# Quantised weights transposed by DMA instead of by TensorE, and a new order of the work, in a one-core adaLN block

**Profile.** How to read it: one execution, slowest core, us unless ns; L and a number is a source line. 1 busy time by engine, 2 the same in 40 slices (tenths; PEclk the granted TensorE clock), 3 DMA queues, 4 the chain that set the end, 5 groups by cost and what they waited for, 6 DMA issues and landing times.

```text
span 115.6 us, 2247 instructions
## 1 busy us (share of the span) xinstructions
PE 107.8 (93%) x708; PEld 94.0 (81%) x708; DVE 95.5 (83%) x250; ACT 77.4 (67%) x192; POOL 55.0 (48%) x73
## 2 busy tenths in 40 slices
PE   0599999999999998999999999999999999999980
PEld 0598897878888996989998878787788779999970
DVE  0394899999998999999989999989999868368541
ACT  1401669998699975798699888786997899400000
POOL 6060607009359821897075646934634196934000
PEclk9999999999999999999999999999999999999999
DMA  3899968920130000000000000000000200002222
GB/s 118 291 292 402 410 237 268 297 57 0 24 69 0 6 0 0 0 6 0 3 0 0 3 0 6 0 3 1 0 0 0 91 6 0 0 0 91 99 91 91
DMA packets 5288, 8.55 MB, mean 74 GB/s; under 512 B 1430, under 2 KB 2716, under 8 KB 5276
## 3 DMA queue, kind: packets, MB, share of 16 engines
q1 hardware_dynamic: 4992, 7.87, 20.5%
q10 hardware_dynamic: 284, 0.53, 1.4%
HBM read 7.35 MB, written 1.05 MB: 73 GB/s over the span
## 4 chain that ended last, share of the span: by engine, by line
PE 57%; DVE 1%; issue 0%
PE bank L1411 26%; PE bank L1431 13%; PE bank L1353 11%; PE bank L1399 3%; PE bank L1252 2%; PE bank L1379 2%; PE bank L1420 1%; DVE y L1014 0%; DVE x L1019 0%; PE bank L1273 0%; DVE mv L938 0%
## 5 line engine op out<-in xcount | busy, mean ns | idle before, releaser
L1411 PE MATMUL bank<-hhi,wguT 128*128 128x512 f32 x64 | 26.1, 407 | 0.0
L442 POOL TENSOR_TENSOR acc<-acc,sq 128x512 f32<-128x512 f32 x14 | 18.4, 1316 | 14.8 <-ACT sq L622 14.4
L1411 PE MATMUL bank<-hlo,wguT 128*128 128x512 f32 x64 | 25.2, 394 | 0.0
L436 POOL TENSOR_TENSOR hlo<-h,hhi 128x512 fp32r<-128x512 f32 x6 | 7.6, 1286 | 17.3 <-ACT hhi L530 10.1
L1431 PE MATMUL bank<-wprT,ghi 128*128 128x256 f32 x64 | 15.5, 284 | 0.0
L1431 PE MATMUL bank<-wprT,glo 128*128 128x256 f32 x64 | 15.4, 283 | 0.0
L1411 PEld LDWEIGHTS bank<-hhi,wguT 128*128 128x128 f32 x64 | 12.0, 188 | 3.1 <-ACT sg L610 0.4
L1411 PEld LDWEIGHTS bank<-hlo,wguT 128*128 128x128 f32 x64 | 12.1, 188 | 2.3
L993 DVE TENSOR_TENSOR bank<-bank,sg 128x512 f32<-128x512 f32 x16 | 11.0, 690 | 1.9 <-ACT sg L610 1.6
L1431 PEld LDWEIGHTS bank<-wprT,glo 128*128 128x128 f32 x64 | 12.3, 192 | 0.0
L1431 PEld LDWEIGHTS bank<-wprT,ghi 128*128 128x128 f32 x64 | 12.3, 192 | 0.0
(11 more groups left out here) (138 smaller groups left out, 282.3 us busy)
## 6 DMA issues: line engine op xcount, KB each, us to landing
raw<-in_L_ffn_w_gate_up SPq DMA_DIRECT2D x4, 512.0 KB, 7.9
x<-in_L_attn_hidden_states SPq DMA_DIRECT2D x4, 256.0 KB, 4.8
raw<-in_L_ffn_w_proj SPq DMA_DIRECT2D x2, 512.0 KB, 5.1
out<-x SPq DMA_DIRECT2D x4, 256.0 KB, 2.0
wqkv<-in_L_attn_w_qkv SPq DMA_DIRECT2D x3, 256.0 KB, 5.9
wmod<-in_L_wmod SPq DMA_DIRECT2D x1, 768.0 KB, 7.4
wmod<-in_L_wmod ACTq DMA_DIRECT2D x1, 512.0 KB, 5.7
wmod<-in_L_wmod SPq DMA_DIRECT2D x1, 256.0 KB, 6.2
```

Source lines behind the costliest of these rows:

```text
L436: pool.tensor_tensor(hlo[:, dc, use % B, :], h32[:, dc, :], hhi[:, dc, use % B, :].bitcast(F32), ALU.subtract).then_inc(s_lo[use], 1)
L442: pool.tensor_tensor(acc[:, b, :], acc[:, b, :], sq[:, u % NSQ, :], ALU.add).then_inc(s_acc, 1)
L1411: ins = pe.matmul(ps[:, :], wguT[:, c + (0 if name == "gate" else PR_CHUNKS), dc, t, :], half[:, dc, b, :], start=(dc == 0 and h == 0), st ...
```

**Timings so far.**

| what | value |
|---|---|
| time, median of 3 runs | 116.82 us (116.66 to 117.41) |
| profiled execution | 117.4 us, span in the profile 115.6 us |
| TensorE busy (matmuls) | 107.8 us, 93% of the span, 708 instructions |
| VectorE busy | 95.5 us, 83% |
| ScalarE busy | 77.4 us, 67% |
| GpSimd busy | 55.0 us, 48% |
| granted TensorE clock | full in all 40 slices |
| share of the chain that ended last | gate and up products (L1411) 26%, outputs (L1431) 13%, scores, values and context (L1353) 11%, weight transposes (L1399) 3% |

**Computes.**

```python
mod = (silu(c) @ wmod).reshape(2, 6, 1, 256)          # c: 2 x 256
sa, ca, ga, sb, cb, gb = mod[:, 0], ..., mod[:, 5]     # ga, gb: kept away from 0
h = layernorm(x) * (1 + ca) + sa                       # x: 2 x 512 x 256
q, k, v = split(h @ w_qkv.T + b_qkv)
x = x + ga * (softmax(q @ k.T / 16) @ v @ w_out.T + b_out)
h = layernorm(x) * (1 + cb) + sb
def ternary_quant(w):                                  # groups of 64 in a row, bf16
    scale = mean(|w|) of the group
    w_hat = clip(round(w / scale), -1, 1) * scale
    return w + (w_hat - w)
gate, up = split(h @ ternary_quant(w_gate_up).T)       # w_gate_up: 2048 x 256
hn = rms_norm(silu(gate) * up)
x = x + gb * (hn @ ternary_quant(w_proj).T)            # w_proj: 256 x 1024
```

**Patch.** The transposes of the six chunks leave TensorE. SyncE issues for each a DMA that transposes a 128 x 1024 chunk in bf16 from `diff` in SBUF to `wTb` in SBUF, and ScalarE copies from there; the gate and up weights are loaded with rows laid out so that the blocks come out in the same order. The row `c` is loaded first and alone on ScalarE's queue, the modulation weights behind it and the biases last; `c` gets its own small transpose. The dummy products are 15, all at the head, where they were 12 in three places (8 at the head, 2 and 2 in the middle). The lists of all five engines and the banks are in a new order.

```diff
+        wTb = sb("wTb", [P, 2, CH // P, P], BF16)
-            gu_v = wgu_d.rearrange("(c p t) d -> c p (t d)", p=P, t=CT)
+            gu_v = wgu_d.rearrange("(c t p) d -> c p t d", p=P, t=CT)
...
+            def transpose_w(k):
+                sp.wait_ge(s_diff, k + 1)
+                if k >= 2:
+                    sp.wait_ge(s_wT, 2 * (k - 2) + 2)
+                sp.dma_start_transpose(wTb[:, k % 2, :, :], diff[:, k % NDIFF, :]).then_inc(d_wT[k], 16)
...
             load_x(0, 0)
             load_x(0, 1)
+            load_x(1, 0)
+            load_out()
+            load_modulation(1)
             load_query_key()
-            load_x(1, 0)
-            load_modulation(1)
-            load_out()
             load_x(1, 1)
             load_value()
             load_w(0)
             load_w(1)
             load_w(2)
             load_w(3)
+            load_modulation(2)
             load_w(4)
-            load_modulation(2)
             load_w(5)
             spread_bias()
+            transpose_w(0)
+            transpose_w(1)
             spread_gate()
-            store(0)
...
+            transpose_w(2)
+            transpose_w(3)
+            transpose_w(4)
+            transpose_w(5)
+            store(0, 2)
...
             def w_t(k, half):
                 c = QORDER[k]
-                ps = written(act, "wT", k, half)
+                act.wait_ge(d_wT[k], 16)
                 if c < GU_CHUNKS:
-                    dst = wguT[:, c, half, :, :].rearrange("p t h -> p (t h)")
-                    ins = act.activation(dst, ps[:, :], ACT.Copy)
+                    src = wTb[:, k % 2, half:CH // P:2, :]
+                    ins = act.activation(wguT[:, c, half, :, :], src, ACT.Copy)
                 else:
                     oc = c - GU_CHUNKS
-                    ins = act.activation(wprT[:, half * CT:(half + 1) * CT, oc * P:(oc + 1) * P],
-                                         ps.rearrange("p (h o) -> p h o", h=CT), ACT.Copy)
+                    src = wTb[:, k % 2, half * CT:(half + 1) * CT, :]
+                    ins = act.activation(wprT[:, half * CT:(half + 1) * CT, oc * P:(oc + 1) * P], src, ACT.Copy)
                 ins.then_inc(s_wT, 1)
...
+            load_c()
+            load_modulation(0)
             load_rows()
-            load_modulation(0)
...
                 elif step == 4:
                     dve.wait_ge(s_scaleB, k + 1)
                     if k >= NDIFF:
-                        written(dve, "wT", k - NDIFF, 1)
+                        dve.wait_ge(d_wT[k - NDIFF], 16)
...
-            def w_t(k, half):
-                c = QORDER[k]
-                pe.wait_ge(s_diff, k + 1)
-                ps = take("wT", k, half)
-                for t in range(CT):
-                    cols_t = slice(t * D + half * P, t * D + (half + 1) * P) if c < GU_CHUNKS \
-                        else slice(half * P * CT + t, (half + 1) * P * CT, CT)
-                    dst = ps[:, t * P:(t + 1) * P]
-                    ins = pe.matmul(dst, diff[:, k % NDIFF, cols_t], identb[:, :], start=True, stop=True)
-                done(ins, "wT", k, half)
...
+            warm(6)
+            c_columns()
+            warm(4)
+            warm(5)
+            modulation("modA", SA, 4, P)
+            wo_t()
+            modulation_t("modAT", 0, P)
+            modulation("modG", GA, 2, P)
             columns()
-            warm(5)
-            warm(3)
-            modulation("modA", SA, 4, P)
             z_t("zT", 0, 0)
-            modulation_t("modAT", 0, P)
+            z_t("zT", 0, 1)
+            modulation_t("modGT", 1, P)
             query_key(0)
             query_key(1)
```

More of the change, by code:

```diff
@@ L109, in build @@
         ident = sb("ident", [P, P])
-        identb = sb("identb", [P, P], BF16)
         ones = sb("ones", [P, P])
-        rows = sb("rows", [6, D])
-        cols = sb("cols_sb", [P, 2, DC, 6])
+        crow = sb("crow", [B, D])
+        rows = sb("rows", [4, D])
+        ccols = sb("ccols_sb", [P, DC, B])
+        cols = sb("cols_sb", [P, 2, DC, 4])
         ec = sb("ec", [P, 2, B])
@@ L265, in build @@
         s_wT = sem("s_wT")
+        d_wT = [sem(f"d_wT{k}") for k in range(NCH)]
         s_sg = sem("s_sg")
@@ L354, in spread_gate, with store @@
                 broadcast(gbc, s_gbc, gb_d, d_gbs, gbB, d_gb)
-            def store(n):
-                sp.wait_ge(s_out, n + 2)
+            def store(n, count):
+                sp.wait_ge(s_out, n + count)
                 b, i = n // TB, n % TB
-                sp.dma_start(out_v[b, :, i * D:(i + 2) * D],
-                             x[:, n:n + 2, :].rearrange("p i d -> p (i d)")).then_inc(d_out, 16)
+                sp.dma_start(out_v[b, :, i * D:(i + count) * D],
+                             x[:, n:n + count, :].rearrange("p i d -> p (i d)")).then_inc(d_out, 16)
             load_x(0, 0)
             load_x(0, 1)
+            load_x(1, 0)
+            load_out()
+            load_modulation(1)
             load_query_key()
-            load_x(1, 0)
-            load_modulation(1)
-            load_out()
             load_x(1, 1)
@@ L373, in _ @@
             load_w(3)
+            load_modulation(2)
             load_w(4)
-            load_modulation(2)
             load_w(5)
             spread_bias()
+            transpose_w(0)
+            transpose_w(1)
             spread_gate()
-            store(0)
[L380 to L383, removed]
+            transpose_w(2)
[3 more added lines that the diff above has]
+            store(0, 2)
+            store(2, 2)
+            store(4, 2)
+            store(6, 2)
+            sp.wait_ge(d_out, 16 * 4)
         @block.gpsimd
@@ L498, in _, with load_c @@
         def _(act):
+            def load_c():
+                act.dma_start(crow[:, :], c_d).then_inc(d_c, 16)
             def load_rows():
[L500 to L502 removed]
+                act.dma_start(rows[0:3, :], bqkv_d.rearrange("(r d) -> r d", r=3)).then_inc(d_rows, 16)
+                act.dma_start(rows[3:4, :], bout_d.rearrange("(r d) -> r d", r=1)).then_inc(d_rows, 16)
             def load_modulation(part):
@@ L654, in _ @@
+            v_hi(2)
             exponentials(0)
             exponentials(1)
-            v_hi(1)
-            t_hi(1, 0)
[L658 to L664, removed]
+            magnitudes(3, 1)
+            spread_scales(2)
+            exponentials(2)
+            v_hi(3)
+            prob_t(0)
+            v_hi(4)
+            t_hi(1, 0)
             prob_t(1)
             t_hi(1, 1)
-            exponentials(2)
@@ L668, in _ @@
-            magnitudes(3, 1)
+            magnitudes(4, 0)
+            v_hi(5)
             prob_t(2)
-            v_hi(5)
+            v_hi(6)
             exponentials(3)
-            magnitudes(4, 0)
-            v_hi(6)
+            magnitudes(4, 1)
             prob_t(3)
+            v_hi(7)
+            cast(5)
+            spread_scales(3)
             exponentials(4)
-            spread_scales(3)
+            exponentials(5)
+            w_t(0, 0)
+            w_t(0, 1)
             prob_t(4)
-            exponentials(5)
@@ L693, in _ @@
             prob_t(7)
-            w_t(2, 0)
-            silu(0)
-            silu(1)
             square(0)
             w_t(2, 1)
+            silu(1)
+            spread_scales(4)
+            square(1)
+            silu(2)
             product_hi(0)
-            spread_scales(4)
-            silu(2)
-            square(1)
             w_t(3, 0)
+            silu(3)
+            w_t(3, 1)
+            square(2)
             product_hi(1)
-            w_t(3, 1)
-            silu(3)
-            square(2)
+            silu(4)
@@ L708, in _ @@
+            spread_scales(5)
             product_hi(2)
-            silu(4)
+            silu(5)
+            input_chunk("z2T", 1, 0)
+            input_chunk("z2T", 1, 1)
+            silu(6)
+            silu(7)
             square(3)
-            silu(5)
+            product_hi(3)
             square(4)
[L713 to L716, removed]
             product_hi(4)
-            silu(7)
             square(5)
+            product_hi(5)
@@ L720, in _ @@
+            silu(8)
             square(6)
-            product_hi(5)
             product_hi(6)
-            silu(8)
             silu(9)
             square(7)
-            spread_scales(5)
+            product_hi(7)
+            square(8)
+            product_hi(8)
             silu(10)
-            square(8)
-            product_hi(7)
+            square(9)
             silu(11)
-            square(9)
-            product_hi(8)
             product_hi(9)
+            w_t(4, 0)
+            square(10)
@@ L734, in _ @@
+            square(11)
+            product_hi(10)
             silu(12)
-            w_t(4, 0)
+            silu(13)
+            product_hi(11)
             w_t(4, 1)
-            silu(13)
-            square(10)
-            product_hi(10)
-            square(11)
-            product_hi(11)
-            square(12)
-            product_hi(12)
```

(232 more changed lines are left out.)

186 lines of the change are left out of this document (83 added, 103 removed), and 28 rows, old and new, of the table _ORDER.

**Outcome.** Change in run time: -1.3%.

In the comparison that belongs to the prediction the changed kernel takes 115.13 us (median of 4 runs, 114.76 to 115.47) against 116.74 us before: a ratio of 0.9867 with a 95% interval of 0.9818 to 0.9915, so 1.6 us or 1.3% less. A second comparison, ten runs of the changed kernel beside nineteen of before, gave 116.37 against 117.0 us: 0.9948 (0.9920 to 0.9976), 0.6 us less. The change is faster in both, by less than half of the forecast 3.5 us.

The account below looks back on a forecast made before the run. TensorE was taken to bound the kernel from 45.63 us to the end. Gains of 3.0 + 0.6 + 0.3 = 3.9 us off 116.8 gave 112.9, plus 0.4 for transfer losses: 113.3 us, range 110.8 to 117.2.

Parts of the forecast that it names:

- the main term: TensorE from 45.63 us to the end: removing 48 weight transposes of six chunks takes about 3.0 us off the chain.
- the head: Kernel start: modulation weights issued some 0.6 us earlier, first real products at 8.29 us follow; 0.3 us counted as gain.
- the middle: TensorE mid-kernel: two pairs of dummy products, 0.61 us each, go; 0.6 of the 1.2 us counted as gain.
- the transfers: Six 256 KB transposes within SBUF on SyncE's queue: mostly hidden by earlier DVE steps, 0.4 us added for losses.
- strongest way to the other side: Transposing transfers take 12 us or more each, gate products and last outputs wait: about 121 us; slower by over 1%: 0.15.
- the spread of the gate: SyncE's queue: a small store of 8.2 us between the second and the third, covered by the 0.4 us for losses.

**Why the prediction was wrong.**

The prediction said 113.3 us, 3.5 us under the 116.8 us it started from; the measured gain is 1.6 us in the first comparison and 0.6 us in the second. The direction was right, and the main term nearly so. What failed are the two smaller gains in the sum, at the head and in the middle, and the missing term for new waits.

**The main cause.** The kernel is faster since the 48 weight transposes left TensorE, which was the bound from the first gate product to the end. With as many products of the same size put back into the changed kernel it took 118.7 us, 1.4% more than before; without them the same kernel is 0.5 to 1.3% under before. The freed time is therefore worth 2.3 to 3.2 us by the two ratios of the changed kernel, each known to 0.3 to 0.5%, against 3.0 us in the sum. By the traces it counts in full behind the first gate product (1.8 us for 24 products) and by about half in front of it (0.7 us), where TensorE waits for VectorE anyway.

**The step that failed: the head.** The sum took the modulation weights' earlier issue as an earlier start of the first real products, 0.3 us of gain. Two things were wrong in that. In before the first real products didn't wait for the weights: these landed at 7.6 us, and TensorE went straight on from its dummy products at 8.29 us. And the weights, issued 0.6 us earlier, don't land earlier: at 7.8 and 9.0 us in two traces of the changed kernel, where TensorE has run out of dummy products and waits for them. The first modulation products start at 8.14, 8.27 and 8.29 us in three traces with the old head, and at 7.98, 9.01, 9.18, 9.20 and 9.64 us in five executions of the changed kernel or of variants that leave its head alone. Nothing behind makes up for a late start: the first gate product follows after 52.10 us when the start is at 9.20 and after 51.61 us when it is at 7.98. With the execution that starts at 9.20 us the term is a loss of 0.9 us.

What sets the landing is known only in part. With the biases loaded ahead of the modulation weights again, the time was the same (0.9951 against 0.9948) and the start at 9.46 us in the one trace, so nothing points to the two small rows. With the old order of the 256 KB loads on SyncE's queue the start was at 8.40 us in one execution; with that old order and only the head of the change it was at 8.90 us in another. So all five traces with the old order of large loads start by 8.90 us, and five of the six with the new order at 9.01 us or later. That points to the order of the large loads, but with one execution of each kernel and a spread of 1.7 us among those with the same head it isn't shown.

**The second step that failed: the middle.** The sum took 0.6 us for the dummy products. Taking them out of the kernel before gained nothing (1.0029 of before, 0.9992 to 1.0066). And the sum had no term for what the new order of VectorE's work costs TensorE, beyond the 0.4 us for the transfers. It brings TensorE 1.5 and 2.0 us of waits before 52 us in two traces, where before shows 0.3. The largest, 1.0 us at 38 us in both, comes from VectorE's list, where three quantising steps stand in front of two value steps that TensorE needs. With only those two moved forward that wait was gone, another one grew from 0.4 to 1.3 us, and TensorE came from the first value product to the first output product in 72.82 instead of 73.62 us, 0.8 us less. The time was 0.9833 of before (0.9801 to 0.9866), which is 1.3 us under the changed kernel's 0.9948 but only 0.4 us under its 0.9867, so the size of the gain is open. VectorE in an execution of the changed kernel with a span of 114.6 us (start, length, instruction):

```profile
34.91 0.63 DVE L1008 TENSOR_TENSOR diff<-diff,wq 128x1024 bf16<-128x1024 bf16 x1
35.46 1.21 DVE L998 SCALAR_TENSOR_TENSOR quant<-wq,ginv 128x1024 int16<-128x1024 bf16 x1
36.59 1.24 DVE L1010 TENSOR_TENSOR diff<-diff,wq 128x1024 bf16<-128x1024 bf16 x1
37.75 0.69 DVE L993 TENSOR_SCALAR gscale<-gsum 128x16 bf16<-128x16 f32 x1
38.35 0.41 DVE L1001 TENSOR_SCALAR quant<-quant 128x1024 int16<-128x1024 int16 x1
...
38.82 0.41 DVE L927 TENSOR_TENSOR z<-bank,gaB_sb 128x256 f32<-128x256 f32 x1
```

and GpSimd in the same stretch:

```profile
36.25 1.03 POOL L447 TENSOR_TENSOR Vlo<-z,Vhi 128x256 fp32r<-128x256 f32 x1 [4.20 <-ACT Vhi L567]
37.23 2.12 POOL L432 TENSOR_TENSOR x<-x,gcbB_sb 128x256 f32<-128x256 f32 x2
```

The step that writes `diff` takes 1.24 us at 36.59 us and the next one, on 16 values a row, 0.69 us, where most such steps of this execution take 0.63 to 0.69 and 0.17 us. Together that is 1.1 us, as much as TensorE's wait, and both lie beside operations of GpSimd. The Trainium skill, page "SBUF — State Buffer", section "Who interferes with whom", states that a VectorE instruction with two inputs in SBUF contends with a GpSimd instruction that reads SBUF. The 1.24 us step, which reads `diff` and `wq`, agrees with that, and so does the only other long one of its line in this execution, 1.23 us at 29.51 us, while GpSimd worked from 28.90 to 32.05 us. But not every such overlap costs VectorE something: at 85.1 us a step with two inputs in SBUF took 0.68 us beside GpSimd's long run of sums. The short step reads one tensor, and no run shows why it took longer. That GpSimd made this wait is argued from the overlap and wasn't tested alone.

**The bounded step, the transfers.** The sum kept 0.4 us for them, and its strongest way to the other side was a transfer of 12 us or more. Five of the six land in 3.1 us, the one right behind a 256 KB broadcast in 6.1 to 6.6, and no engine waits for them in the changed kernel, so the term is 0. What the prediction named beside them, the spread of the gate in the same queue, is where they can hurt: with the transposes alone in the old order, and the last of them behind that spread, the kernel took 122.0 us. There the last transfer was issued 0.7 us late and took 5.7 us beside the spread's 256 KB broadcast, and TensorE waited 3.9 us for it.

**The sum again, by the traces** (before with a span of 115.6 us, an execution of the changed kernel with 114.6 us): head +0.9; from there to the first gate product -0.5; from there to the first output product -1.4; the outputs the same. In front of the first gate product the work that left or moved is 1.53 (weight transposes) + 1.22 (dummy products) + 0.44 (a probability transpose that moved behind the gate products) - 0.52 (the small transposes of the biases that moved in) = 2.7 us; 1.7 us of it came back as waits, 0.5 us as time, and some 0.5 us stay unassigned.

**What to carry to other kernels.**

Work that leaves the engine that is the bound pays in full only where that engine has no waits; list its waits stretch by stretch, and count the stretches in which a second engine is as busy at the fraction that a run shows, here about one half. Idle time that dummy products fill is not gained by taking them out. Before an earlier load is counted as an earlier start, look whether the first product waited for that load at all: here it followed dummy products. And an earlier issue was not an earlier landing while other large loads were in flight, so look at more than one execution of a reordered head.

**What the runs showed of the hardware.**

A 128 x 1024 transpose in bf16 by DMA within SBUF lands in 3.1 us, of which the DMA engines are busy for 1.4 us; it holds SyncE's queue for 1.23 us, and costs some 1,000 packets under 512 bytes (7,766 against 1,430 for six). Right behind a 256 KB broadcast it took 5.7 us in the kernel with the transposes alone, and 6.1 and 6.6 us in two executions of the changed kernel.

TensorE's granted clock fell after idle stretches, to 0.55 to 0.59 after 3.9 us without a product in the kernel with the transposes alone, and in the execution with the value steps moved, after 2.2 us of waiting for the modulation weights (window, length, busy us and count of PE, PEld, DVE, ACT, POOL, then granted clock, DMA share, GB/s):

```profile
8.00:10.00 2.00, 0.36 (x8) 0.39 (x12) 1.00 (x4) 0.00 (x0) 0.77 (x2) 0.87 1.04 351
10.00:12.00 2.00, 2.00 (x23) 1.29 (x17) 0.93 (x3) 0.18 (x1) 0.79 (x2) 0.50 1.08 371
12.00:14.00 2.00, 2.00 (x18) 1.54 (x19) 1.14 (x6) 0.42 (x1) 0.00 (x0) 0.78 1.09 354
```

0.50 is the lower of the two levels, 1.2 GHz. With the biases loaded first it fell to the same 0.50 (12 to 14 us) after a wait of 2.8 us at that place. In an execution of the changed kernel with 1.5 us of waiting there, and in one with 2.1 us in the variant without a sum on VectorE, the clock stayed at 1.0. So a late landing at the head can cost more than its own length.
